# Householder step on VectorE: tau's reciprocal ahead of the row sum, q ahead of m

**Trace summary.** One profiled execution on the slowest core, in us unless ns is written; L12 is line 12 of the kernel. 1 busy time (PEld: TensorE's weight loads), 2 busy tenths in 40 slices (PEclk: granted clock), 3 DMA queues, 4 the chain that ended last, 5 costly groups with the idle time before them and its releaser, 6 DMA issues.

```text
span 1295.5 us, 20918 instructions
## 1 busy us (share of the span) xinstructions
PE 1117.7 (86%) x5316; PEld 739.6 (57%) x5316; DVE 1053.4 (81%) x4143; ACT 827.2 (64%) x1924; POOL 118.3 (9%) x346
## 2 busy tenths in 40 slices
PE   6889998888756664499999999999999999899997
PEld 5677777777635553288788854433334444445444
DVE  6988888888999998668866568877777787678887
ACT  4555555555356663022377768877779998987883
POOL 4222222222200000022000000000000000000000
PEclk9999999999967666599999999999999999999999
DMA  8300000000000000000000000000000000002114
GB/s 238 98 1 1 1 1 1 2 1 1 1 1 0 1 1 0 1 0 0 0 1 0 0 0 0 0 1 0 0 0 1 0 0 0 1 1 66 49 33 114
DMA packets 23036, 19.93 MB, mean 15 GB/s; under 512 B 788, under 2 KB 17848, under 8 KB 22968
## 3 DMA queue, kind: packets, MB, share of 16 engines
q1 hardware_dynamic: 22968, 19.22, 5.3%
HBM read 10.83 MB, written 8.39 MB: 15 GB/s over the span
## 4 chain that ended last, share of the span: by engine, by line
PE 39%; DVE 38%; ACT 13%; issue 6%; DMA 1%; DVEq 1%; SPq 1%; ACTq 0%; POOL 0%; POOLq 0%
PE bank L650 39%; DVE work L930 15%; ACT work L614 6%; DVE step_cols L930 4%; ACT work L622 3%; DVE work L1144 2%; DVE work L1146 2%; ACT step_cols L485 2%; DVE work L1409 2%; DVE H L1428 1%; DVE work L1415 1%; DVE work L1413 1%; DVE H L930 1%; DMA X<-in_x_dram 1%; DVE work L1428 1%
## 5 line engine op out<-in xcount | busy, mean ns | idle before, releaser
L650 PE MATMUL bank<-work 128*128 128x1 f32 (+46 forms) x1050 | 290.7, 408 | 36.8 <-DVE work L930 24.4
L930 DVE SCALAR_TENSOR_TENSOR work<-work 128x12 f32<-128x12 f32 (+5 forms) x726 | 229.9, 346 | 79.8 <-ACT work L622 75.5
L650 PEld LDWEIGHTS bank<-work 128*128 128x128 f32 x1050 | 241.3, 318 | 87.4 <-DVE work L930 82.9
L614 ACT ACTIVATE work<-bank,bias_cols,sign_tmp 128x512 f32<-128x512 f32 (+2 forms) x364 | 248.3, 761 | 31.2 <-PE bank L650 30.8
L650 PE MATMUL bank<-work,split_weights 128*128 128x512 f16 (+2 forms) x768 | 172.7, 371 | 6.2 <-DVE work L1428 4.3
L650 PEld LDWEIGHTS bank<-work,split_weights 128*128 128x128 f16 x768 | 71.2, 98 | 96.0 <-DVE work L1428 11.5
L622 ACT ACTIVATE work<-work 128x512 f32<-128x512 f32 (+2 forms) x132 | 81.5, 622 | 53.1 <-DVE work L1409 26.6
L650 PE MATMUL bank<-H,split_weights 128*128 x336 | 81.3, 393 | 8.4 <-ACT work L614 6.3
L650 PE MATMUL bank<-H,gate_weights 128*128 x192 | 85.0, 597 | 1.3 <-ACT H L578 1.1
L650 PE MATMUL bank<-normal_turned,split_weights 128*128 128x504 f16 (+1 forms) x396 | 80.6, 355 | 6.5 <-ACT work L614 6.5
L650 PE MATMUL bank<-pack_tile,split_weights 128*128 128x512 f16 x360 | 82.5, 379 | 4.2 <-ACT work L614 4.2
(11 more groups left out here) (318 smaller groups left out, 2115.1 us busy)
## 6 DMA issues: line engine op xcount, KB each, us to landing
out_dram<-X SPq DMA_DIRECT2D x32, 256.0 KB, 2.4
w<-in_L_gnn_W_dram SPq DMA_DIRECT2D x2, 64.0 KB
wg<-in_L_gnn_Wg_dram SPq DMA_DIRECT2D x2, 64.0 KB
X<-in_x_dram SPq DMA_DIRECT2D x8, 0.5 KB, 10.8
adj_s<-in_adj_dram SPq DMA_DIRECT2D x1, 64.0 KB, 2.0
bias_rows<-in_L_gnn_b_dram SPq DMA_DIRECT2D x2, 0.5 KB
bias_rows<-in_L_gnn_bg_dram SPq DMA_DIRECT2D x2, 0.5 KB
bias_rows<-in_L_gnn_bih_dram SPq DMA_DIRECT2D x1, 8.0 KB
```

The lines of the kernel that those rows point to most:

```text
L614: A_.activation(unit(gate_slot[a][gi], z), unit(bank[4 * a + gi], z), GATE_FUNC[gi], bias=bias_cols[:, c:c + 1], scale=1.0 if p == 1 else ...
L650: return T.matmul(dst, lhsT, rhs, start=kw.get("start", True), stop=kw.get("stop", True))
L930: return D.scalar_tensor_tensor(dst, in0, scalar, in1, op0, op1)
```

**Timings so far.**

| what | value |
|---|---|
| median of three runs | 1296.78 us (1296.38 to 1296.82) |
| profiled execution, time | 1297.19 us |
| profiled execution, span | 1295.5 us |
| TensorE matmul busy | 86% of the span |
| VectorE busy | 81% |
| ScalarE busy | 64% |
| chain that ended last | PE 39%, DVE 38%, ACT 13%, issue 6% |
| one step in the middle (beta at 202.14, next beta at 204.61) | 2.47 us |
| row sum at width 55 | 0.21 us, its accumulator read starts 0.13 behind it and takes 0.08 |
| row sum at width 118 | 0.28 us, its accumulator read starts 0.20 behind it and takes 0.08 |

**Reference program.**

```python
L_norm = d_inv_sqrt[:, None] * L * d_inv_sqrt[None, :]
_, U = jnp.linalg.eigh(L_norm)
agg = jnp.einsum('mn,bnd->bmd', U.T, features)
h = jax.nn.relu(agg @ W1 + b1)
out = h @ W2 + b2
return jnp.einsum('nm,bmd->bnd', U, out)
```

**Modification.** Inside the step, the reciprocal that gives tau moves from behind the row sum to directly behind the denominator. The product q moves from behind m to ahead of it. So x now waits for m where it waited for q, and the two waits in front of x change their order: the engine's own result first, then the scaled y. No operation is added or taken away.

```diff
                 den_done = ops(stt(den, alpha, beta, norm2, ALU.mult, ALU.add))
+                after(den_done)
+                D.reciprocal(tau, den).then_inc(tau_ready, 1)
                 dve.wait_ge(prod_psum, k + 1)
                 quad_done = ops(D.tensor_tensor_reduce(scratch[:, w:N], p_rowx[:, w:N], x_row[:, w:N], 1.0, 0.0,
                                                        ALU.mult, ALU.add, quad))
-                after(den_done)
-                D.reciprocal(tau, den).then_inc(tau_ready, 1)
+                dve.wait_ge(inv_below_ready, k + 1)
+                dve.wait_ge(tau_ready, k + 1)
+                stt(q_col, x_col, tau, inv_below, ALU.mult, ALU.mult)
                 after(quad_done)
                 stt(m_col, p_rowx[:, w:w + 1], beta, quad, ALU.mult, ALU.add).then_inc(m_ready, 1)
-                dve.wait_ge(tau_ready, k + 1)
-                dve.wait_ge(inv_below_ready, k + 1)
-                q_done = ops(stt(q_col, x_col, tau, inv_below, ALU.mult, ALU.mult))
+                dve.wait_ge(m_ready, k + 1)
                 dve.wait_ge(ysc_ready, k + 1)
-                after(q_done)
                 stt(x_col, q_col, m_col, y_scaled, ALU.mult, ALU.subtract).then_inc(x_ready, 1)
```

**Outcome.** Change in run time: +0.32%.

The changed kernel takes 1301.19 us (median of seven runs, 1300.08 to 1301.85), the kernel before 1296.61 us (1296.35 to 1297.2): a ratio of 1.0032, with a 95% interval of 1.0022 to 1.0041. It is slower by 4.6 us.

The account below looks back on a forecast made before the run. The prediction took each Householder step as a closed loop through x, ending in VectorE's chain. A mean delay near 0.045 us over 126 steps gave 5.7 us more, so 1302.4 us, range 1296.5 to 1310.

Parts of the forecast that it names:

- The step is a closed loop through x, with no slack behind it: Each of 126 Householder steps, 2.47 us in the middle: every later operation follows x, so nothing fills its delay.
- The scaled y ends last in the middle, q at the wide steps: Waits before x: mid-width scaled y ends at 203.28, q at 203.20; at wide steps q is last, at 37.36.
- The reciprocal gains nothing, the row sum moves to 0.35 behind the denominator, m ends 0.84 behind it, x starts at 0.89: Middle steps: reciprocal hardly earlier, row sum from 202.60 to about 202.82, m ends at 203.31, x 0.04 us later.
- 0 to 0.02 us more at the wide steps: Wide steps: the row sum waits for its product anyway, hiding part of the delay; 0 to 0.02 us expected.
- the way to a faster kernel: Wide steps: new wait order cuts q-to-x gap from 0.10 to 0.04, row sum slides closer; 1294 us; chance of faster 0.09.
- About 0.10 us more at the narrow steps: Narrow steps: the row sum is short and hides nothing of the delay; about 0.10 us more.
- The mean was to be 0.045 us: Mean delay over the Householder steps: near 0.045 us each, 126 x 0.045 = 5.7 us in all.

**Why the prediction was right in the time, and where its steps failed.**

**The main cause.** The changed kernel is 4.6 us slower (1301.19 against 1296.61 us), and 3.7 us of it are in the Householder stage, where the narrower half of the steps grew by 0.06 us each. From the start of tau's denominator to the start of the next x they take 0.90 to 0.91 us instead of 0.85. Two things hold x there, and each does so alone. One is the order of the operations together with q's waits: m stands behind q, and q starts 0.10 us behind tau's end, because its wait for tau is written last. So m ends at 0.86, and x follows it by 0.04. The other is the order of the two waits in front of x: the one for the scaled y of ScalarE, which these steps wait for, is now written last, and there x starts 0.10 us behind the event instead of 0.04. What shows it, from the changed kernel and three edits of it; the last column leaves out the single steps that differ from the kernel before by more than 0.1 us:

| kernel | what holds x | denominator to x, steps 66 to 124 (widths 61 to 3) | mean change of such a step against before |
|---|---|---|---|
| changed | both | 0.91 us | +0.058 us |
| changed, tau's wait in front of q written first | scaled y's wait | 0.91 us | +0.055 us |
| changed, one joint wait in front of x | m | 0.90 us | +0.043 us |
| changed, both edits | neither | 0.85 us | +0.003 us |

With both edits the kernel took 1294.47 us where the kernel before took 1297.3. And with nothing but the two waits in front of x exchanged, the kernel before itself went to 1300.33 us from 1297.56. So the slowdown is not in a longer operation or a busier engine; it is in the 0.06 to 0.07 us that a wait written last adds in front of q and of x, taken sixty times and more. Of the 2.8 us that the kernel with both edits gained on the kernel before, a large part is not of this kind: in the two traces 2.2 us come from single long steps that fell away or moved.

**"The step is a closed loop through x, with no slack behind it": right.** A later x moved everything behind it. In the changed kernel the time from x to the next beta was the same at the same width (1.30 us at the step of width 55, where it was 1.29), so the delay of x is the delay of the step.

**"The scaled y ends last in the middle, q at the wide steps": right**, and the reason that the widths came out differently. The border lies at width 61: down to there x mostly started 0.10 behind q, and at nearly all narrower steps 0.03 behind the scaled y.

**"The reciprocal gains nothing, the row sum moves to 0.35 behind the denominator, m ends 0.84 behind it, x starts at 0.89": right within 0.02 us.** Measured were 0.33 for the row sum, 0.86 for m's end and 0.90 for x. But the path was another, and the agreement is luck. q was to follow the row sum's accumulator read, at 0.49. That read started at 0.45, and q at 0.52, 0.10 behind tau's end, since its wait for tau was written last. With that wait written first q started with the read, at 0.45, and m ended at 0.80: the later row sum alone would not have delayed x at this width. And the scaled y was taken to end where it ended before, with 0.04 from there to x. It did (0.79 us behind the denominator, before 0.81), but its wait was now the one written last and cost 0.10, which held x at 0.90 to 0.91 as well.

**"0 to 0.02 us more at the wide steps": wrong, they became 0.03 us shorter** (steps 0 to 24, -0.80 us in all). The prediction had seen the gap of 0.10 us between q's end and x, and named the order of the waits as the way to a faster kernel. It was the order of the waits: with that alone exchanged in the kernel before, x followed q by 0.04 and the wide steps gained 0.85 us in all. The prediction saw only this half of the exchange. The other half is the loss: where the scaled y ends last, the same exchange raised its price from 0.03 to 0.10, and with it alone the narrower half of the steps (widths 61 to 3) of the kernel before grew by 3.05 us in all.

**"About 0.10 us more at the narrow steps": too much, it was 0.06.** The prediction showed no row for it. Apart from a single long step, only four of the last steps lost 0.10 or more, those in which x had come 0.78 to 0.80 us behind the denominator. At most narrow steps it was 0.83 to 0.87, because x waited for the scaled y there, and so there was less to lose. The mean was to be 0.045 us; measured it is 3.7 us over 125 steps, 0.030. So the stage lost 3.7 us where 5.7 were forecast. The rest of the 4.6 us, below 1 us, is outside the stage and no run explains it. That 1302.4 came so near 1301.19 is in part luck: the loss of a step in the middle was right in size for another reason, and 0.9 us from outside the stage made up for half of what the stage fell short of the forecast.

**Which half of the change costs.** With the reciprocal moved alone the kernel took 1315.44 us, with q moved alone 1305.47 us, with both 1301.19, all above the kernel before. The two halves lean on each other: q ahead of m takes back most of what the late row sum costs, and the early reciprocal takes the row sum out of q's way at the wide steps.

**Where a wait becomes an instruction of its own.** The Trainium skill says on its page Perfetto Trace Analysis, in the section Identifying Dependency Chains, that an instruction that waits on several engines may have separate EventSemaphore instructions put in front of it for the further conditions. The trace agrees: with the waits in front of x exchanged the chain shows such an instruction at the line of the wait written last, 0.02 us, and 0.04 us of issue behind it. The Trainium skill's page VectorE: DVE Perf Modes, in the section Rules for kernel authors, advises for chained operations to minimize the count of operations, not of semaphores. In this stage the measurement decides otherwise: with the same operations, and tau's wait written first in both, one wait less in front of x took the kernel from 1.0021 to 0.9977 of the kernel before. Of the 5.5 us between these two in the traces of the stage, 2.1 are single long steps and 3.4 the others.

**What to carry to other kernels.**

Where one operation waits for two events in a loop that has no slack, find out from the trace which of them ends last, and write the wait for that one first; here the other order cost 0.06 to 0.07 us each time. If either can be last, let both producers count up one semaphore and wait once, provided that neither can run a step ahead of the other. And before moving an operation ahead of another in an in-order queue, write down at several widths what holds the loop, because a delay at the narrow steps can outweigh a gain at the wide ones.

**What the hardware showed that was not expected.**

- A wait's price depended on its place among the waits in front of a VectorE operation. Behind the event of the wait written first the operation started 0.03 to 0.05 us later, behind that of the wait written last 0.10 to 0.11 us. It was seen in both orders for x behind q, for x behind ScalarE's scaled y and for q behind tau; for x behind m only with m's wait written first (0.04). With one joint wait x started 0.03 to 0.04 behind whichever came last.
- Single steps were up to 0.5 us longer than their neighbours, at the same places in both kernels (steps 22, 43 and 107, for instance). In a good part of them the late VectorE instruction stands a multiple of 128 instructions from the late one of the others: numbers 448, 704, 832, 1856, 1984 and 2240 of its stream, 0.25 to 0.37 us late, whatever the operation. With one wait less in each step these numbers fell elsewhere, and the steps that differ by 0.1 us or more were 2.1 us shorter in sum. What causes the delay stays open.
